# A two-layer graph network on one core: the first stage and the first scatter made one block

## The chip, the core and the metric

The kernel runs on one core of a Trainium2 chip. The metric is the device time of one execution in microseconds (us); lower is better. All times come from runs on the chip or from one profiled execution of the kernel before.

## What is computed

A graph with 1250 nodes of 512 features and 21,250 edges, sorted by target node, passes through two layers. The part that the change touches is the first layer:

```
h   = relu(layernorm(x))                                  # 1250 x 512
weight[r] = sum over b of w_comp[r, b] * bases[b]         # 32 relations, 8 bases
msg[e]    = (h[src[e]] @ weight[etype[e]]) * norm[e]
x   = x + segment_sum(msg, dst) + h_bias
```

The second layer takes `relu(layernorm(x))` through a two-layer perceptron on every edge and one on every node (`W1` to `W4`), sums the messages by target node and normalises. The change leaves that code as it is.

## The kernel before

The edges are padded to 168 tiles of 128 (`T`), one edge to a partition. Layer one does not multiply each message by its own matrix. It first builds, for every target node and each of the 8 bases, the weighted sum of the source rows: this is `G`, 4 blocks of 128 features x 8 bases x 1266 nodes, 40,512 columns of SBUF (`[P, KC, NB, NPAD]`). Then `apply_bases` multiplies `G` by the bases.

The order on each engine is written out by hand: every engine has its own program in a block, engines wait for each other through semaphores, and at a block's end all of them meet.

**First stage (lines 109 to 303, a block of its own).** The DMA queue of SyncE (SP) loads `dst_idx` and `x`; that of ScalarE (ACT) loads `src_idx`, `norm_sb`, `w_comp` and then the edge types, each repeated over 32 partitions (`etype_b`, 8 transfers, L296). VectorE (DVE) prepares the indices, takes the statistics of `x` (L233, L236), normalises (L241), and compares the types with the relation number of the partition, which gives the one-hot `type_hot` (L246, two instructions of 2688 columns). TensorE (PE) multiplies the one-hot by `w_comp`: 42 products of 32 columns (L278), each for four tiles of edges. DVE multiplies the result by the edge weights, which gives `coef` (L255): 8 coefficients an edge. ACT applies the relu (L303) and SP stores the rows as `h0_rows` in DRAM (L165). The tiles called `h` in the trace are `h0` in the code, and those called `l_ps` are `ps` of the scatter.

**Scatter (`scatter_layer0`, L340, the next block).** GpSimd (POOL) gathers the source rows of a tile from DRAM by an indirect DMA into one of 8 buffers (`rows`, L365); gather number 9 and each later one waits until PE has finished with the buffer (`mm_done`). DVE builds a tile's selection matrix `S` from target and coefficients (`build_s`, L380). PE multiplies rows and `S` (`products`, L373, four products of 128x128, each recorded as two passes) into one of 8 banks of PSUM. DVE adds the bank to the window of `G` that belongs to the tile (`add_to_g`, L393). Before the first add `G` is set to zero in three parts: DVE 15,192 columns (L446), ACT 15,192 (L410), POOL 10,128 behind its eighth gather (L369). The flag `wide` chooses a slower general form of the loop; here the loop of lines 448 to 461 runs, in groups of four tiles.

Of the kernel before, what the change touches and what calls it, by code (L numbers as in the profile page):

```python
# [25 lines left out]
P = 128  # L26
# [28 lines left out]
EPS = 1e-5  # L55

# [13 lines left out]
def gnn_kernel(nc, x, src_t, dst_t, dst_e, etype, norm_t, edge_attr, bases, w_comp, h_bias, w1, b1,  # L70
# [12 lines left out]
    with ExitStack() as whole:  # L83
# [25 lines left out]
        with ExitStack() as st:  # L109
            norm_sb = sbuf(st, "norm_sb", [P, T])  # L110
            wc = sbuf(st, "wc", [P, QT, NB])
            etype_b = sbuf(st, "etype_b", [P, CHUNKS, TCH * P], I32)
            type_hot = sbuf(st, "type_hot", [P, CHUNKS, TCH * P])
            rel_id_i = sbuf(st, "rel_id_i", [P, 1], I32)
            rel_id = sbuf(st, "rel_id", [P, 1])
            half_i = sbuf(st, "half_i", [P, 1], I32)
            half_f = sbuf(st, "half_f", [P, 1])
            ones = sbuf(st, "ones", [1, P])
            base_f = sbuf(st, "base_f", [1, T])
            off = sbuf(st, "off", [P, T])  # L120
            far = sbuf(st, "far", [P, 2])
            far1 = sbuf(st, "far1", [P, 1])
            wide_f = sbuf(st, "wide_f", [1, 2])
            stats = sbuf(st, "stats", [NP, NT, 6])
            mv = sbuf(st, "mv", [NP, NT, 2])
            std = sbuf(st, "std", [NP, NT])
            rstd = sbuf(st, "rstd", [NP, NT])
            eps = sbuf(st, "eps", [NP, 1])
            h0 = sbuf(st, "h0", [NP, NT, D])
            base_ps = psum(st, "base_ps", [P, 512])  # L130
            far_ps = psum(st, "far_ps", [P, 512])
            coef_ps = psum(st, "coef_ps", [P, CHUNKS, 2, 512])

            idx_in = sem(st, "idx_in")
            x_in = [sem(st, f"x_in{i}") for i in range(NT // 2)]
            type_in = [sem(st, f"type_in{i}") for i in range(CHUNKS)]
            made = sem(st, "made")
            pads = sem(st, "pads")
            consts = sem(st, "consts")
            base_done = sem(st, "base_done")  # L140
            base_at = sem(st, "base_at")
            check = sem(st, "check")
            far_t = sem(st, "far_t")
            flag_at = sem(st, "flag_at")
            hot = sem(st, "hot")
            coef_mm = sem(st, "coef_mm")
            wc_in = sem(st, "wc_in")
            stat = sem(st, "stat")
            std_at = sem(st, "std_at")
            norm_at = sem(st, "norm_at")  # L150
            h_at = sem(st, "h_at")
            h_out = sem(st, "h_out")
            with nc.Block() as block:
                @block.sync
                def _(eng):

                    eng.dma_start(dst_idx[:, :], dst_t).then_inc(idx_in, 16)
                    for i in range(NT // 2):
                        for own in NP_CUTS:
                            eng.dma_start(x1[own, 2 * i:2 * i + 2, :], x_v[own, 2 * i:2 * i + 2, :])\  # L160
                                .then_inc(x_in[i], 16)
                    for t in range(0, NT, 2):
                        eng.wait_ge(h_at, t + 2)
                        for own in NP_CUTS:
                            eng.dma_start(h0_v[own, t:t + 2, :], h0[own, t:t + 2, :]).then_inc(h_out, 16)  # L165
                    eng.wait_ge(h_out, 32 * (NT // 2))

                @block.gpsimd
                def _(eng):

                    eng.memset(ident[:, :], 0.0).then_inc(made, 1)
                    eng.wait_ge(made, 1)
                    eng.affine_select(out=ident[:, :], in_=ident[:, :], compare_op=ALU.not_equal,
                                      fill=1.0, base=0, pattern=[[-1, P]], channel_multiplier=1)\
                        .then_inc(made, 1)
                    eng.iota(iota[:, :], [[1, WN]], base=0, channel_multiplier=0,
                             allow_small_or_imprecise_dtypes=True).then_inc(made, 1)
                    eng.iota(rel_id_i[:, :], [[0, 1]], base=0, channel_multiplier=1).then_inc(made, 1)
                    eng.iota(half_i[:, :], [[0, 1]], base=0, channel_multiplier=1).then_inc(made, 1)

                @block.vector
                def _(eng):
                    eng.memset(ones[:, :], 1.0).then_inc(consts, 1)
                    eng.memset(dst_rel[:, T:T + ROWS], -1.0).then_inc(consts, 1)
                    eng.memset(coef[:, T:T + ROWS, :], 0.0).then_inc(consts, 1)
                    eng.memset(far[:, :], 0.0).then_inc(consts, 1)
                    eng.memset(eps[:, :], EPS).then_inc(consts, 1)
                    eng.memset(wc[:, :, :], 0.0).then_inc(consts, 1)
                    eng.wait_ge(idx_in, 48)

                    eng.tensor_scalar(dst_row[:, :], dst_idx[:, :], 0.0, None, ALU.max)\
                        .then_inc(base_done, 1)
                    eng.wait_ge(base_done, 1)
                    eng.tensor_copy(base_f[:, :], dst_row[0:1, :]).then_inc(base_done, 1)
                    eng.wait_ge(made, 5)
                    eng.tensor_scalar(rel_id_i[:, :], rel_id_i[:, :], R - 1, None, ALU.bitwise_and)\
                        .then_inc(base_done, 1)
                    eng.wait_ge(base_done, 3)
                    eng.tensor_copy(rel_id[:, :], rel_id_i[:, :]).then_inc(base_done, 1)
                    eng.tensor_scalar(half_i[:, :], half_i[:, :], 1, None, ALU.logical_shift_right)\  # L200
                        .then_inc(base_done, 1)
                    eng.wait_ge(base_done, 5)
                    eng.tensor_copy(half_f[:, :], half_i[:, :]).then_inc(base_done, 1)

                    eng.wait_ge(base_at, 1)
                    eng.tensor_tensor(dst_rel[:, 0:T], dst_idx[:, :], base_ps[:, 0:T], ALU.subtract)\
                        .then_inc(check, 1)
                    eng.wait_ge(base_done, 6)
                    eng.tensor_scalar(win_node[BR:BR + 2 * WN, :], base_ps[BR:BR + 2 * WN, 0:T],
                                      half_f[BR:BR + 2 * WN, :], -BR / 2, ALU.add, ALU.add)\  # L210
                        .then_inc(base_done, 1)
                    eng.wait_ge(check, 1)
                    eng.tensor_scalar(off[:, :], dst_rel[:, 0:T], -(WN - 1) / 2, None, ALU.add)\
                        .then_inc(check, 1)
                    eng.wait_ge(check, 2)
                    eng.tensor_tensor(off[:, :], off[:, :], off[:, :], ALU.mult).then_inc(check, 1)
                    eng.wait_ge(check, 3)
                    eng.wait_ge(consts, 5)
                    eng.reduce_max(far[:, 0:1], off[:, 0:FULL], axis=AX_X).then_inc(check, 1)
                    if REST:  # L220
                        eng.reduce_max(far[0:REST, 1:2], off[0:REST, FULL:FULL + 1], axis=AX_X)\
                            .then_inc(check, 1)
                    eng.wait_ge(check, 4 + (REST > 0))
                    eng.reduce_max(far1[:, :], far[:, :], axis=AX_X).then_inc(check, 1)
                    eng.wait_ge(far_t, 1)
                    eng.reduce_max(wide_f[:, 0:1], far_ps[0:1, 0:P], axis=AX_X).then_inc(flag_at, 1)
                    eng.wait_ge(flag_at, 1)
                    eng.tensor_scalar(wide[:, :], wide_f[:, 0:1], (WN / 2) ** 2, None, ALU.is_ge)\
                        .then_inc(flag_at, 1)

                    for t in range(NT):
                        eng.wait_ge(x_in[t // 2], 32)
                        eng.bn_stats(stats[:, t, :], x1[:, t, :]).then_inc(stat, 1)  # L233
                    for t in range(NT):
                        eng.wait_ge(stat, t + 1)
                        eng.bn_aggr(mv[:, t, :], stats[:, t, :]).then_inc(stat, 1)  # L236
                    eng.wait_ge(std_at, 1)
                    eng.reciprocal(rstd[:, :], std[:, :]).then_inc(norm_at, 1)
                    eng.wait_ge(norm_at, 1)
                    for t in range(NT):  # L240
# [1392 lines left out]
```

## Time and profile before

| | us |
|---|---|
| median of 3 runs (1550.8 to 1559.61) | 1555.49 |
| the profiled execution, its own time | 1553.5 |
| its span, first to last instruction | 1551.6 |
| PE busy | 1377.4 (89%) |
| DVE busy | 1007.4 (65%) |
| ACT busy | 859.2 (55%) |
| POOL busy | 496.4 (32%) |

The shares are means over stages that differ. In the page's 40 slices of 38.8 us each PE stands at 2 and 5 tenths in the first two and at 8 or 9 in most of the later ones. The first stage and the scatter are the first 279 us. Every engine waits at a block's end, so what ends those 279 us earlier or later moves all that follows. Rows are read as: start, duration, engine and line, operation, output<-input; in brackets the idle time of the engine before, and what ended it. "issue" is time in which the engine waited for nothing that the profile shows.

### The profile page before, as it was taken

How to read it: one execution, taken by the hardware profiler on the slowest of the kernel's cores; microseconds unless marked ns; L12 is line 12 of the kernel's file. 1: busy time of each engine (PE TensorE's matmuls, PEld its weight loads, DVE VectorE, ACT ScalarE, POOL GpSimd, SP SyncE). 2: the span in 40 equal slices, each digit the busy share in tenths (PEclk: the TensorE clock that was granted, in tenths of full speed). 3: DMA queues.
4: the chain of work that ended last, by engine and by line, in shares of the span. 5: the costliest groups of instructions: out<-in, count | busy, mean ns of one | idle time of the engine just before them, and what ended most of it. 6: DMA issues, size and time to landing. Idle time of an engine off the chain costs nothing. (4 is left out here: it accounts for less than half of the span.)

```text
span 1551.6 us, 24091 instructions
## 1 busy us (share of the span) xinstructions
PE 1377.4 (89%) x7439; PEld 1158.6 (75%) x7439; DVE 1007.4 (65%) x1828; ACT 859.2 (55%) x761; POOL 496.4 (32%) x513
## 2 busy tenths in 40 slices
PE   2598888799899695699999999999999999995994
PEld 2587777577677474588888888888888888884773
DVE  4587777544444663577777777777777777762346
ACT  1300000233233231698888888888888888883551
POOL 0577777300000103333333333333333333201520
PEclk9899999899999797899999999999999999995997
DMA  9377777222222335433333333333332233203002
GB/s 210 92 207 205 207 206 208 75 76 78 64 74 74 117 120 150 113 96 87 86 98 98 85 87 91 88 86 93 91 99 85 86 93 86 61 1 110 1 0 66
DMA packets 70939, 157.01 MB, mean 101 GB/s; under 512 B 12998, under 2 KB 18758, under 8 KB 70894
## 3 DMA queue, kind: packets, MB, share of 16 engines
q0 software_dynamic: 26880, 88.10, 19.9%
q1 hardware_dynamic: 37414, 64.42, 14.4%
q10 hardware_dynamic: 6600, 3.95, 1.4%
q8 instruction: 20, 0.33, 0.1%
q14 instruction: 25, 0.20, 0.0%
HBM read 143.56 MB, written 12.87 MB: 101 GB/s over the span
## 5 line engine op out<-in xcount | busy, mean ns | idle before, releaser
L1214 POOL DMA_INDIRECT X<-xa_rows,src_idx x168 | 161.8, 963 | 544.0 <-DVE U L1095 424.9
L934 PE MATMUL pz<-w_hi,h_hi 128*128 128x512 f32 x672 | 272.3, 405 | 0.0
L934 PE MATMUL pz<-w_hi,h_lo 128*128 128x512 f32 x672 | 263.6, 392 | 0.0
L934 PE MATMUL pz<-w_lo,h_hi 128*128 128x512 f32 x672 | 262.6, 391 | 0.0
L543 ACT ACTIVATE g_hi<-G 128x625 fp32r x64 | 46.6, 727 | 368.8 <-PEq L550 217.2
L373 PE MATMUL l_ps<-S,rows 128*128 128x128 f32 x1344 | 190.1, 289 | 38.6 <-DMA rows<-h_rows,src_idx 17.5
L373 PEld LDWEIGHTS l_ps<-S,rows 128*128 128x128 f32 x1344 | 166.6, 196 | 62.1 <-issue 40.0
L1095 DVE TENSOR_TENSOR U<-U,X 128x2048 f32<-128x2048 f32 x84 | 191.8, 2284 | 6.5 <-ACT U L1023 6.2
L365 POOL DMA_INDIRECT rows<-h_rows,src_idx x168 | 162.6, 968 | 99.0 <-PEq L416 48.3
L941 PEld LDWEIGHTS pg<-one,U 128*128 128x128 f32 x1344 | 174.3, 198 | 16.3 <-DVE U L1095 6.1
L941 PE MATMUL pg<-one,U 128*128 128x16 f32 x1344 | 164.8, 260 | 5.9 <-DVE U L1095 5.9
L1023 ACT ACTIVATE U<-U,quarter 128x2048 f32<-128x2048 f32 x84 | 168.4, 2005 | 0.5
L1100 DVE TENSOR_TENSOR h_lo<-pt,h_hi 128x512 fp32r<-128x512 f32 x168 | 115.8, 689 | 77.3 <-ACT h_hi L1030 56.8
L1108 DVE TENSOR_TENSOR X<-pz,b2b 128x512 f32<-128x512 f32 x168 | 114.9, 685 | 75.9 <-PE pz L934 75.3
L1019 ACT ACTIVATE U<-U 128x2048 f32<-128x2048 f32 x84 | 159.8, 1902 | 0.1
L1030 ACT ACTIVATE h_hi<-pt 128x512 fp32r<-128x512 f32 x168 | 98.5, 586 | 99.1 <-PE pz L934 52.2
L393 DVE TENSOR_TENSOR G<-G,l_ps 128x512 f32 x168 | 115.4, 687 | 53.5 <-PE l_ps L373 45.4
L934 PEld LDWEIGHTS pz<-w_hi,h_lo 128*128 128x128 f32 x672 | 126.2, 188 | 29.5
L934 PEld LDWEIGHTS pz<-w_lo,h_hi 128*128 128x128 f32 x672 | 126.9, 189 | 25.0
L934 PEld LDWEIGHTS pz<-w_hi,h_hi 128*128 128x128 f32 x672 | 126.7, 189 | 24.9 <-DVE h_lo L1100 0.4
L561 PE MATMUL b_ps<-wb_hi,g_hi 128*125 128x512 f32 x320 | 128.8, 403 | 14.8 <-DVE wb_lo L579 14.8
L576 DVE TENSOR_TENSOR g_lo<-G,g_hi 128x625 fp32r<-128x625 f32 x64 | 55.1, 860 | 129.4 <-ACT g_hi L543 126.9
(153 smaller groups left out, 2317.3 us busy)
## 6 DMA issues: line engine op xcount, KB each, us to landing
coef<-in_bases SPq DMA_DIRECT2D x64, 256.0 KB, 2.6
ea<-in_edge_attr SPq DMA_DIRECT2D x84, 128.0 KB, 2.6
wx<-xb_parts SPq DMA_DIRECT2D x168, 64.0 KB, 1.8
xb_parts<-parts_b SPq DMA_DIRECT2D x10, 448.0 KB
etype_b<-in_etype ACTq DMA_DIRECT2D x8, 336.0 KB, 12.7
rows<-h_rows,src_idx POOLq DMA_INDIRECT x168, 3.7
dst_b<-in_dst_e SPq DMA_DIRECT2D x42, 64.0 KB, 2.3
X<-xa_rows,src_idx POOLq DMA_INDIRECT x168, 3.7
```

The source lines that it names most:

```text
L365: eng.indirect_dma_start(rows[:, q, :], None, h0_rows, bass.IndirectOffsetOnAxis(ap=src_idx[:, t:t + 1], axis=0))\
L373: mm = eng.matmul(ps[:, bank, c * NB * WN:(c + 1) * NB * WN], rows[:, q, c * P:(c + 1) * P], S[:, q, :, :].rearrange("p b n -> p (b n)"), ...
L393: return eng.tensor_tensor(window, window, ps[:, bank, :].rearrange("p (m n) -> p m n", n=WN), ALU.add)
L561: mm = eng.matmul(ps[0:NP, k, :], g[:, s, cols], w[:, s, :], start=(m == 0 and n == 0), stop=(m == pieces - 1 and n == 2))
L934: mm = eng.matmul(pz2[:, k % 2, :], part[:, k % 2, c * P:(c + 1) * P], w[:, c, :], start=(n == 0), stop=(n == 3 * KC - 1))
L941: mm = eng.matmul(pg[:, k % 2, c * WN:(c + 1) * WN], U2[:, s, k * D + c * P:k * D + (c + 1) * P], one[:, s, k, :], start=True, stop=True)
L1019: eng.activation(u[:, d % 2, :], u[:, d % 2, :], ACT.Arctan).then_inc(done, 1)
L1023: eng.activation(u[:, d % 2, :], u[:, d % 2, :], ACT.Sin, bias=quarter[:, :], scale=-2.0)\
L1095: eng.tensor_tensor(u[:, d % 2, :], u[:, d % 2, :], z[:, d % 2, :], ALU.mult)\
L1100: eng.tensor_tensor(h_lo[:, k % 2, :], pt[:, k % 2, :], h_hi[:, k % 2, :].bitcast(F32), ALU.subtract).then_inc(lo_at, 1)
L1108: eng.tensor_tensor(X2[:, d % 2, k * D:(k + 1) * D], pz2[:, k % 2, :], b2b[:, :], ALU.add)\
L1214: eng.indirect_dma_start(X[:, s, k * D:(k + 1) * D], None, xa_rows, bass.IndirectOffsetOnAxis(ap=src_idx[:, t:t + 1], axis=0))\
```

## The change

The two blocks become one; the code of the first stage moves into `scatter_layer0`. Its temporaries, from `small` to `h0`, now lie in the same columns as `G`, at its upper end (from column `TEMP_AT` = 26,816 on), so parts of `G` can be set to zero only when the temporaries in them are no longer needed.

- The edge types are loaded once, on 4 partitions (`et`), not repeated over 32. DVE copies them to `et_r` (two copies of 4x2688); PE repeats them over the partitions by a product with a selection matrix, 11 times up to 512 columns into three PSUM banks (`broadcast`); DVE compares straight from PSUM, 11 instructions (`type_rows`). One of these stands ahead of the statistics, four between them, six behind the normalisation. The products with `w_comp` keep their 32 columns and follow the comparisons four at a time.
- `G` is set to zero in eight pieces: ACT columns 0 to 15,000 ahead of the standard deviation; POOL 15,000 to 26,816 in four pieces of 2954 behind the copies of the types; ACT 5120 columns (where `h0` was) once `h0_rows` is stored and 5376 (where the types were) behind the last broadcast; DVE 3200 behind the coefficients.
- The test for the general form is finished behind the normalisation. The gathers start when the flag is there and `h0_rows` is stored, without the meeting of all engines between the blocks.

```diff
-                    for c in range(CHUNKS):
-                        for q in range(QT):
-                            rows = etype_b[q * R:(q + 1) * R, c, :].rearrange("p (j e) -> p j e", e=P)
-                            eng.dma_start(rows, types[c, q].partition_broadcast(R))\
-                                .then_inc(type_in[c], 16)
...
-            if t == ROWS - 1:
-                eng.memset(zero_part(2), 0.0).then_inc(g_zero, 1)
...
+            eng.dma_start(et[:, :].rearrange("q (m e) -> q m e", e=P),
+                          etype.rearrange("(m q e) -> q m e", q=QT, e=P)).then_inc(type_in, 16)
...
+            eng.wait_ge(type_at, 3)
+            step = -(-(TEMP_AT - A_CUT) // 4)
+            for z in range(A_CUT, TEMP_AT, step):
+                eng.memset(flat[:, z:min(z + step, TEMP_AT)], 0.0).then_inc(g_zero, 1)
+            eng.wait_ge(flag_at, 2)
             general = eng.value_load(wide[0:1, 0:1], min_val=0, max_val=1)
+            eng.wait_ge(idx_in, 32)
+            eng.wait_ge(h_out, stored)
             with eng.If(general == 0):
                 gathers(eng, mm_done, 1)
...
+            def broadcast(n):
+                wait(eng, hot_at, n - TYPE_BANKS + 1)
+                cols = cols_of(n)
+                w = cols.stop - cols.start
+                eng.matmul(type_ps[:, n % TYPE_BANKS, 0:w], sel_r[:, :], et_r[:, cols],
+                           start=True, stop=True).then_inc(type_mm, 1)
...
+                    width = QT * NB
+                    mm = eng.matmul(coef_ps[:, 2 * c + h, first:first + width],
+                                    hot[:, n % 4, j * P:(j + 1) * P], wc[:, 0:width], start=True,
+                                    stop=True)
...
+            def type_rows(n):
+                cols = cols_of(n)
+                w = cols.stop - cols.start
+                eng.wait_ge(type_mm, n + 1)
+                wait(eng, coef_mm, (n - 3) * QT)
+                eng.tensor_scalar(hot[:, n % 4, 0:w], type_ps[:, n % TYPE_BANKS, 0:w], rel_id, None,
+                                  ALU.is_equal).then_inc(hot_at, 1)
...
             general = eng.value_load(wide[0:1, 0:1], min_val=0, max_val=1)
+            eng.memset(flat[:, TEMP_AT:ET_AT], 0.0).then_inc(g_zero, 1)
             with eng.If(general == 0):
                 starts = [eng.alloc_register(f"l0_start{k}") for k in range(TG)]
                 eng.sem_inc(added, BANKS)
                 for k in range(ROWS):
                     build_s(eng, k, k, dst_rel[:, k:k + 1]).then_inc(s_at, 1)
-                eng.memset(zero_part(0), 0.0).then_inc(g_zero, 1)
-                eng.wait_ge(g_zero, 3)
+                eng.wait_ge(g_zero, 8)
```

On POOL, between the start of the scatter and its last gather, the order before is:

```order
L399 TENSOR_LOAD wide
L399 ISA x2
L400 COMPARE_AND_BRANCH
L365 DMA rows<-h_rows,src_idx 128x512 [waits mm_done] x8
L369 MEMSET G 128x10128
L365 DMA rows<-h_rows,src_idx 128x512 [waits mm_done] x160
```

and now, from the end of the preparations on:

```order
L307 AFFINE_SELECT small<-small 4x128 [waits made]
L312 MEMSET G 128x2954 [waits type_at]
L312 MEMSET G 128x2954 x3
L314 TENSOR_LOAD wide [waits flag_at]
L314 ISA x2
L317 COMPARE_AND_BRANCH [waits h_out,idx_in]
L252 DMA rows<-h_rows,src_idx 128x512 [waits mm_done] x168
```

The filling of `G` has moved ahead of the first gather, and all 168 gathers stand in one row.

On DVE, from the normalisation to the scatter's loop, the order before is (`type_hot` is the one-hot, `S` the selection matrix):

```order
L241 TENSOR_SCALAR h<-x,mv,rstd 125x512 x9
L246 TENSOR_SCALAR type_hot<-etype_b,rel_id 128x2688 [waits type_in0]
L255 TENSOR_TENSOR coef<-coef_ps,norm_sb 128x512 [waits coef_mm]
L255 TENSOR_TENSOR coef<-coef_ps,norm_sb 128x160 [waits coef_mm]
L153 UNCONDITIONAL_BRANCH
L437 UNCONDITIONAL_BRANCH [waits barrier_Pool_Activation_PE_DVE_SP_release]
L440 TENSOR_LOAD wide
L380 SCALAR_TENSOR_TENSOR S<-iota,dst_rel,coef 128x128 x8
L446 MEMSET G 128x15192
L448 UNCONDITIONAL_BRANCH [waits g_zero]
```

and now, from the statistics on (`hot` is the one-hot, `l_ps` PSUM, `small` the temporaries):

```order
L418 BN_STATS small<-x 125x6 [waits x_in3] x2
L413 TENSOR_SCALAR hot<-l_ps,small 128x512 [waits coef_mm,type_mm]
L475 TENSOR_SCALAR h<-x,small 125x512 x9
L478 TENSOR_REDUCE small<-l_ps 1x1 [waits far_t]
L480 TENSOR_SCALAR wide<-small 1x1 [waits flag_at]
L413 TENSOR_SCALAR hot<-l_ps,small 128x512 [waits coef_mm,type_mm] x5
L493 TENSOR_TENSOR coef<-l_ps,small 128x512 [waits coef_mm,norm_in]
L500 TENSOR_LOAD wide [waits h_at,coef_at]
L501 MEMSET G 128x3200
L265 SCALAR_TENSOR_TENSOR S<-iota,dst_rel,coef 128x128 x8
L508 UNCONDITIONAL_BRANCH [waits g_zero]
```

The comparisons have come apart and lie on both sides of the statistics and the normalisation; the meeting of the engines is gone; DVE's share of the filling has shrunk and stands ahead of the selection matrices.

On PE the order before runs through 42 products in one go; now a broadcast stands behind each group of four while any is left. Two such groups (L368 are the products with `w_comp`, L350 the broadcasts):

```order
L368 MATMUL l_ps<-small,hot 128x32 [waits hot_at]
L368 MATMUL l_ps<-small,hot 128x32 x3
L350 MATMUL l_ps<-et_r,sel_r 128x512 [waits hot_at]
L379 MATMUL l_ps<-ident,small 1x128 [waits made,check]
L350 MATMUL l_ps<-et_r,sel_r 128x256 [waits hot_at]
L382 TENSOR_LOAD wide [waits flag_at]
L384 COMPARE_AND_BRANCH [waits coef_at]
```

PE takes up the scatter's loop only behind all products and DVE's last multiplication (`coef_at`).

## Rows read from the trace of the kernel before

**Rows 1.** Stretch, length, busy us (count) of PE, PEld, DVE, ACT, POOL, PEclk, DMA, GB/s.
```profile
150.00:200.00 50.00, 44.03 (x314) 37.75 (x312) 36.42 (x79) 0.00 (x0) 37.92 (x40) 1.00 0.73 206
```

**Rows 2.** The gathers' line: count, duration ns min/median/max, first and last start, landing.
```profile
L365 POOL DMA_INDIRECT rows<-h_rows,src_idx x168: 952/957/1118, 50.0 to 271.0; - x168
...
DMA to landing us min/median/max: 3.4/3.7/4.8
```

**Rows 3.** Timeline from the end of the first stage to the first adds.
```profile
49.93 2.25 DVE L380 SCALAR_TENSOR_TENSOR S<-iota,dst_rel,coef 128x128 f32<-128x128 f32 x8 [1.05 <-issue]
...
55.29 12.72 DVE L446 MEMSET G<- 128x15192 f32 x1 [3.12 <-issue]
55.31 0.96 POOL L365 DMA_INDIRECT rows<-h_rows,src_idx  x1 [0.30 <-issue]
...
60.06 8.55 POOL L369 MEMSET G<- 128x10128 f32 x1
...
68.77 0.96 POOL L365 DMA_INDIRECT rows<-h_rows,src_idx  x1 [0.17 <-issue]
...
72.57 0.96 POOL L365 DMA_INDIRECT rows<-h_rows,src_idx  x1 [0.31 <-issue]
```

**Rows 4.** Timeline of the first stage.
```profile
4.53 0.25 DVE L191 TENSOR_SCALAR dst_row<-dst_idx 128x168 int32<-128x168 int32 x1 [3.42 <-DMA norm_sb<-in_norm_t]
...
6.06 0.33 DVE L206 TENSOR_TENSOR dst_rel<-dst_idx,base_ps 128x168 f32<-128x168 int32 x1 [0.52 <-PE base_ps L266]
...
8.52 0.28 DVE L226 TENSOR_REDUCE wide_f<-far_ps 1x1 f32<-1x128 f32 x1 [0.46 <-PE far_ps L271]
...
8.91 3.64 DVE L233 BATCH_NORM_STATS2 stats<-x 125x6 f32<-125x512 f32 x6
...
17.91 0.76 DVE L236 BATCH_NORM_AGGREGATE mv<-stats 125x2 f32<-125x6 f32 x10
21.46 1.28 ACT L299 ACT_TABLE_LOAD   x1 [21.46 <-issue]
...
23.34 4.66 DVE L241 TENSOR_SCALAR h<-x,mv,rstd 125x512 f32<-125x512 f32 x10
23.93 5.31 ACT L303 ACTIVATE h<-h 125x512 f32<-125x512 f32 x10 [0.86 <-DVE h L241]
```

**Rows 5.** DMA issues of the stage: size, median us to landing.
```profile
etype_b<-in_etype ACTq DMA_DIRECT2D x8, 336.0 KB, 12.7
...
dst_idx<-in_dst_t SPq DMA_DIRECT2D x1, 84.0 KB, 2.5
```

**Rows 6.** Groups by line and shape: count | busy us, mean ns.
```profile
L246 DVE TENSOR_SCALAR type_hot<-etype_b,rel_id 128x2688 f32<-128x2688 int32 x2 | 3.1, 1612 | 0.0
L718 DVE CAST pad_b<-rows_b 16x1024 fp32r<-16x1024 f32 x1 | 0.7, 682 | 0.0
L689 DVE COPY rows_a<-ab_ps 125x512 f32<-125x512 f32 x10 | 6.9, 689 | 13.8 <-PE ab_ps L798 13.7
L278 PE MATMUL coef_ps<-wc,type_hot 128*128 128x32 f32 x84 | 18.1, 401 | 21.2 <-DVE type_hot L246 21.2
L934 PE MATMUL pz<-w_hi,h_hi 128*128 128x512 f32 x672 | 272.3, 405 | 0.0
L410 ACT ACTIVATE G<-zero 128x15192 f32<-128x15192 f32 x1 | 12.9, 12862 | 19.7 <-DVE zero L439 19.7
```

**Rows 7.** The tile products (L373): stretch, length, PE busy (passes), PEld, PEclk, DMA, GB/s.
```profile
53.00:56.00 3.00, 2.25 (x10) 2.28 (x11) 1.00 0.69 188
56.00:60.00 4.00, 3.80 (x24) 3.61 (x22) 1.00 0.76 205
73.00:76.00 3.00, 2.75 (x13) 2.75 (x14) 0.50 0.74 193
80.00:84.00 4.00, 4.00 (x39) 4.00 (x37) 1.00 0.75 207
```

**Rows 8.** Waits of SP's queue: for what, us in total, times, longest.
```profile
SPq L153 <- DMA h_rows<-h: 3.3, 1, 3.3
```

More of the change, by code:

```diff
@@ L306, in gnn_kernel @@
+            sbuf(st, "g_head", [P, TEMP_AT])
+            small = sbuf(st, "small", [P, 1024])
+            hot = sbuf(st, "hot", [P, 4, 512])
+            sel_r = sbuf(st, "sel_r", [QT, P], F32R)
+            with ExitStack() as types:
+                et = sbuf(types, "et", [QT, TQ * P], I32)
+            et_r = sbuf(st, "et_r", [QT, TQ * P], F32R)
+            h0 = sbuf(st, "h0", [NP, NT, D])
+            first_parts = (small, hot, sel_r, et, et_r, h0)
         with ExitStack() as st:
@@ L337, in gnn_kernel, with scatter_layer0, temp @@
                          beta, out_v)
-def scatter_layer0(nc, st, sbuf, psum, sem, G, h0_rows, src_idx, dst_idx, dst_row, dst_rel, coef,
-                   iota, wide):
+def scatter_layer0(nc, st, sbuf, psum, sem, G, first_parts, x1, src_idx, dst_idx, dst_row,
+                   dst_rel, win_node, coef, iota, ident, wide, src_t, dst_t, norm_t, etype, w_comp, x_v, h0_v, h0_rows):
     rows = sbuf(st, "rows", [P, ROWS, D])
     S = sbuf(st, "S", [P, ROWS, NB, WN])
-    ps = psum(st, "l0_ps", [P, BANKS, KC * NB * WN])
+    zero = sbuf(st, "zero", [P, 1])
+    node = sbuf(st, "l0_node", [P, 1])
+    small, hot, sel_r, et, et_r, h0 = first_parts
+    flat = G[:, :, :, :].rearrange("p c b n -> p (c b n)")
+    HOTS = -(-TQ // QT)
+    TYPE_BANKS = 3
+    EARLY = 5
+    def temp(at, n, parts=P):
+        return small[0:parts, at:at + n]
+    at = 0
+    norm_sb = temp(at, T)
+    off = temp(at + T, T)
+    base_f = temp(at + 2 * T, T, 1)
+    at += 3 * T
+    wc = temp(at, P)
+    at += P
+    ones = temp(at, P, 1)
+    at += P
+    sel = temp(at, P, QT)
+    at += P
+    stats = temp(at, NT * 6, NP).rearrange("p (t k) -> p t k", k=6)
+    at += NT * 6
+    mv = temp(at, NT * 2, NP).rearrange("p (t k) -> p t k", k=2)
+    at += NT * 2
+    std = temp(at, NT, NP)
+    rstd = temp(at + NT, NT, NP)
+    eps = temp(at + 2 * NT, 1, NP)
+    at += 2 * NT + 1
+    rel_id_i = temp(at, 1).bitcast(I32)
+    rel_id = temp(at + 1, 1)
+    half_i = temp(at + 2, 1).bitcast(I32)
+    half_f = temp(at + 3, 1)
+    far = temp(at + 4, 2)
+    far1 = temp(at + 6, 1)
+    wide_f = temp(at + 7, 1, 1)
+    ps = psum(st, "l0_ps", [P, BANKS, 512])
+    base_ps = ps[:, 0, :]
+    far_ps = ps[:, 0, P + 128:512]
+    type_ps = ps[:, 1:1 + TYPE_BANKS, :]
+    coef_ps = ps[:, 4:8, :]
+    idx_in = sem(st, "idx_in")
+    norm_in = sem(st, "norm_in")
+    x_in = [sem(st, f"x_in{i}") for i in range(NT // 2)]
+    type_in = sem(st, "type_in")
+    made = sem(st, "made")
+    consts = sem(st, "consts")
+    base_done = sem(st, "base_done")
+    base_at = sem(st, "base_at")
+    check = sem(st, "check")
+    far_t = sem(st, "far_t")
+    flag_at = sem(st, "flag_at")
+    type_at = sem(st, "type_at")
+    type_mm = sem(st, "type_mm")
+    hot_at = sem(st, "hot_at")
+    coef_mm = sem(st, "coef_mm")
+    coef_at = sem(st, "coef_at")
+    wc_in = sem(st, "wc_in")
+    stat = sem(st, "stat")
+    std_at = sem(st, "std_at")
+    norm_at = sem(st, "norm_at")
+    h_at = sem(st, "h_at")
+    h_out = sem(st, "h_out")
@@ L397, in _ @@
         @block.gpsimd
         def _(eng):
+            eng.memset(ident[:, :], 0.0).then_inc(made, 1)
+            eng.wait_ge(made, 1)
+            eng.affine_select(out=ident[:, :], in_=ident[:, :], compare_op=ALU.not_equal,
+                              fill=1.0, base=0, pattern=[[-1, P]], channel_multiplier=1)\
+                .then_inc(made, 1)
+            eng.iota(iota[:, :], [[1, WN]], base=0, channel_multiplier=0,
+                     allow_small_or_imprecise_dtypes=True).then_inc(made, 1)
@@ L406, in _ @@
         def _(eng):
-            eng.wait_ge(zero_at, 1)
-            part = zero_part(1)
-            n = part.shape[1]
-            eng.activation(part, zero[:, :].to_broadcast([P, n]), ACT.Copy).then_inc(g_zero, 1)
+            eng.dma_start(src_idx[:, :], src_t).then_inc(idx_in, 16)
+            eng.dma_start(norm_sb, norm_t).then_inc(norm_in, 16)
+            eng.wait_ge(consts, 6)
+            for q in range(QT):
+                eng.dma_start(wc[q * R:(q + 1) * R, q * NB:(q + 1) * NB], w_comp).then_inc(wc_in, 16)
@@ new lines, in _ @@
+            eng.wait_ge(zero_at, 1)
+            eng.activation(flat[:, 0:A_CUT], zero[:, :].to_broadcast([P, A_CUT]), ACT.Copy)\
+                .then_inc(g_zero, 1)
+            eng.wait_ge(stat, 2 * NT)
+            eng.activation(std, mv[:, :, 1:2].squeeze(2), ACT.Sqrt, bias=eps).then_inc(std_at, 1)
+            for t in range(NT):
+                eng.wait_ge(norm_at, 2 + t)
+                eng.activation(h0[:, t, :], h0[:, t, :], ACT.Relu).then_inc(h_at, 1)
+            eng.wait_ge(h_out, stored)
@@ new lines, in _ @@
+            eng.wait_ge(check, 4 + (REST > 0))
+            eng.reduce_max(far1, far, axis=AX_X).then_inc(check, 1)
+            for t in range(NT):
+                if t % 2 == 0 and 0 < t // 2 < EARLY:
+                    type_rows(t // 2)
+                statistics(t)
+            for t in range(NT):
+                eng.wait_ge(stat, t + 1)
+                eng.bn_aggr(mv[:, t, :], stats[:, t, :]).then_inc(stat, 1)
+            eng.wait_ge(std_at, 1)
+            eng.reciprocal(rstd, std).then_inc(norm_at, 1)
@@ new lines, in _ @@
+            type_rows(EARLY)
+            type_rows(EARLY + 1)
+            for n in range(EARLY + 2, HOTS):
+                type_rows(n)
+            eng.wait_ge(norm_in, 16)
+            for c in range(CHUNKS):
+                for h in range(2):
+                    g0, g1 = (0, HALF) if h == 0 else (HALF, TCH)
+                    t0 = (c * TCH + g0) * QT
+                    n = (g1 - g0) * QT
+                    eng.wait_ge(coef_mm, c * TCH + g1)
+                    eng.tensor_tensor(
+                        coef[:, t0:t0 + n, :],
+                        coef_ps[:, 2 * c + h, 0:n * NB].rearrange("p (t b) -> p t b", b=NB),
+                        norm_sb[:, t0:t0 + n].unsqueeze(2).to_broadcast([P, n, NB]),
+                        ALU.mult).then_inc(coef_at, 1)
```

301 lines of the change are left out of this document (118 added, 183 removed).

## The prediction

> **What bounds the kernel now.** I read the busy times by stretch first. In the middle of the scatter POOL issues 40 gathers in 50 us, 37.92 us of it busy, DVE 36.42 [rows 1]. Second, the line of the gathers: 168 of them, the first at 50.0, the last at 271.0 [rows 2]. Third, the timeline around their start [rows 3], where the reader should see two things. Between two gathers POOL has 0.30 us of "issue" and nothing else, and 37.92 + 40 x 0.30 = 49.9: in the loop it has no time left, and the loop runs at its pace, some 1.265 us a tile. And there is one long gap: eight gathers go out from 50.0 to 60.0, POOL then fills its part of `G` for 8.55 us, and gather nine goes out at 68.77. From there nothing holds POOL up: (271.0 - 68.77) / 159 = 1.272 us a tile. The end of the scatter is therefore the time of gather nine plus a fixed 210 us, and the change is worth as many microseconds as it brings gather nine (and the few behind it) forward.
>
> Behind 50.0 stands the first stage, whose last step are the 42 products with `w_comp`, 18.1 us in a row. In the joined block POOL has no filling left behind gather eight, so gather nine waits for the first tile's product, and that for the coefficients. I follow that chain.
>
> **The change part by part.**
>
> *DVE up to the statistics.* Its first index instruction waited until 4.53 for `norm_sb` [rows 4]. Now it waits for the two index tiles only; `dst_idx`, issued at 0.7, lands 2.5 later [rows 5], so at 3.25. The six small instructions took 1.0 (4.53 to 6.06 less a wait of 0.52); with the copy of the selection matrix 1.15: 4.4. The types, second in SP's queue, should land by 4.5. Two copies of 4x2688 follow. No row shows one; the ends are 1.61 for the old comparison of the same width [rows 6] and 2.45 at the normalisation's 4.66 us for 10 x 512 columns [rows 4]. I take the copy to fp32r on 16 partitions, 682 ns for 1024 [rows 6], the nearest in kind: 1.8 each, so 8.1. The base and range checks took 2.0 (6.06 to 8.52 less the wait of 0.46) [rows 4]: 10.1. The flag's last steps, 0.4, move behind the normalisation.
>
> *Comparisons.* 512 columns from PSUM: between 0.47 (the normalisation, from SBUF) [rows 4] and 0.69 (the copy from PSUM, L689) [rows 6]; I take 0.69 for its source, and 0.05 for the wait. One comes ahead of the statistics, four between them: 5 x 0.74 = 3.7. The ten statistics cost 3.64 / 6 x 10 = 6.1 and the aggregation 0.65 behind the last [rows 4]. So 10.1 + 3.7 + 6.1 + 0.65 = 20.5, where before it was 18.7. For `x` there is no more wait: the repeated types, eight transfers of 336 KB that took 12.7 each [rows 5], are gone from beside it.
>
> *Standard deviation.* Before, ACT's table load began only at 21.46 [rows 4], behind the issue of those eight transfers. Now ACT issues six small ones (to about 3.5), loads a table (1.28), fills 15,000 columns at 12.86 / 15,192 us [rows 6], 12.7, and loads the next table: free at 18.8, ahead of 20.5. Root and reciprocal then cost 0.7: normalisation from 21.2 (before 23.34), to 25.8; the flag to 26.3.
>
> *Coefficients.* The sixth comparison is done at 27.0. PE has made 20 of its 42 products by then, hidden beside the statistics. The other 22 at 18.1 / 42 = 0.43 [rows 6] are 9.5; DVE's comparisons (0.74 for each four, PE 1.7) hide beside them; three broadcasts stand between them on PE, two of 512 columns at up to 0.41 (L934's mean [rows 6]) and one of 256, 1.0 together, and the last multiplication adds 0.4: 37.9. Before, this point came at 48.1.
>
> *To gather nine.* Flag load and branch 1.05, as before [rows 3]; DVE's fill of 3200 columns at 12.72 / 15,192 [rows 3], 2.7; the first `S` 0.3: PE's first tile begins at 42.0. Its eight passes cost 2.25 / 10 = 0.225 each in the first stretch of tile products [rows 7], which is the pace of the half clock (0.21 where the granted clock reads 0.50) and not of the full one (0.10 at 1.00); the clock column reads 1.00 there, and I go by the passes. So 1.8 a tile, later 1.3 (24 passes in 3.80): gather nine at 43.8, tile four done and gather twelve out at 48.7. From then on POOL's pace rules. Gather twelve was at 72.57 [rows 3]: 72.57 - 48.7 = **23.9 us** earlier.
>
> *What hides, and at what price.* The relu ends 5.9 behind the normalisation's start, at 27.1; with two issues and 2.5 to 3.3 to land [rows 5, 8] `h0_rows` is stored by 31, and POOL could send gather nine at 31 + 8 x 1.265 = 41.1, 2.7 ahead of need. POOL's four pieces (11,816 columns, 10.0 us at its 8.55 / 10,128 [rows 3]) lie between 8 and 18, where it has nothing else. ACT's last two (4.3 and 4.6) end near 40; DVE's first add comes at 44 or later. Each would cost its excess over these only.
>
> *A stall.* DVE stood 3.12 us before its fill with nothing to wait for, eight instructions behind a branch [rows 3]. If that comes again behind the eighth `S` it falls on the first add, which has some 2 us of slack (gather 17 needs tile 9, that the second `S` round); ahead of the first `S` it costs all 3.1. I put 1.0 into the sum, with both ends, 0 and 3.1, kept for the range.
>
> *Sum.* 23.9 - 1.0 = 22.9 off the profiled execution's own 1553.5 gives 1530.6. That execution was 2.0 below the median of the three runs (1555.49), so I state 1532.5 as a median. The rest of the program is the same code in the same order: nothing there.
>
> *A rule against it, weighed.* While DVE filled `G` from 55.29 to 68.01, POOL's gathers beside it kept 0.96 us, and POOL's own fill ran beside it from 60.06 [rows 3]. The Trainium skill's page "SBUF — State Buffer", section "SBUF: two separate sides", says that VectorE and GpSimd share a port pair as an exclusive lock, held for a whole instruction, so that the other blocks. By that rule POOL's pieces would stop a two-port DVE instruction. These rows show no blocking between two fills; they do not show a DVE instruction that reads SBUF beside a POOL fill. By the row the sum stays; by the rule it is the second rival.
>
> **The rivals.**
> 1. *PE rises to the full clock early.* The broadcasts of 512 columns keep it busier than 32-column products alone, whose 0.215 a pass is the half clock's pace. At 0.10 to 0.12 a pass the 22 products cost 5 less: 1527.5. Against it: 18 us of them in a row left the pace unchanged, and PE waits between groups.
> 2. *The lock.* An instruction of DVE's checks, which read SBUF, is held until POOL ends a piece of 2954 columns: up to 2.5 us, and as much again if DVE's fill holds back a gather: 1535 to 1537.5. Against it: DVE's fill and POOL's ran side by side.
> 3. *A longer front.* Copies at the upper end (+1.3), the stall in full (+2.1), all four first tiles at half clock (+0.5), 0.2 at each of 11 hand-overs of DVE and PE (+2.2): 6 more, 1538.5. For it: many small waits on two engines, none of which the old trace shows.
> 4. *The gain is eaten in the loop, or more.* If PE stays at the half clock behind the joined start, a tile takes 8 x 0.22 = 1.78, 0.51 above POOL's pace, and PE sets the loop. From tile 45 (23 / 0.51) on the kernel is slower than before; over all 168 tiles it would be 86 - 23 = 63 us slower, 1618. With 15 to 45 such tiles the time lies within 1541 and 1555, the change thus not doing what it says. Against it: from 73 to 84 us the granted clock rose from 0.50 to 1.00 within some 8 us of steady tiles [rows 7], as it must again here.
>
> **How the numbers follow.** The forecast has 0.61, rival 1 0.10, rival 2 0.08, rival 3 0.10, rival 4 within no change 0.06 and slower 0.05. The forecast's own bounds are 1526 to 1539 (stall, copies, comparisons 0.47 to 0.74, 2 us between runs). To hold 8 in 10 with rivals 1 to 3 and the spread of the runs I take 1524 to 1545. A measurement of this kernel can tell about 0.5% (7.8 us) from no change: faster 0.88 (the forecast and rivals 1 to 3, less 0.01 at the edge), same 0.07, slower 0.05.
>
> **What would show it.** Right: gather nine near 44 and gather twelve near 49, then 1.27 a tile, the last gather near 248; statistics ended near 20.5, coefficients near 38, no idle time at the first add for `g_zero`. Rival 1: coefficient products of 0.25 us. Rival 2: idle DVE under POOL's pieces that ends with one of them. Rival 3: DVE idle before its comparisons, waiting for PE. Rival 4: tile products of 1.8 us beyond 60 us. The forecast is wrong if gather nine is set by the store of `h0_rows` or by a fill of `G`, or if the loop's pace no longer is POOL's.

## The result, and the profile after

The median went from 1551.33 us (before, five runs, 1550.80 to 1559.61, three of them those of the table) to 1540.16 us (five runs, 1538.23 to 1542.11): ratio 0.9914, 95% interval 0.9890 to 0.9939. That is faster, by 9 to 17 us. It lies inside the stated range, 7.7 above the stated 1532.5, and the gain is about half of what the sum said. The profiled span fell from 1551.6 to 1538.4, by 13.2.

The gathers' line of the changed kernel answers to [rows 2] (count, duration ns, first and last start, then what POOL waited for before it):

```profile
L252 POOL DMA_INDIRECT rows<-h_rows,src_idx x168: 952/957/3402, 42.6 to 257.7; - x168
...
  issue: 26.2, 86
  PE l_ps L258: 24.7, 81
  PEq L385: 22.0, 1
```

The last gather came 13.3 us earlier (271.0 to 257.7), which is the whole gain of the span. The timeline from the coefficients to the ninth gather answers to [rows 3]:

```profile
36.10 4.47 ACT L338 ACTIVATE G<-zero 128x5120 f32<-128x5120 f32 x1 [6.27 <-DMA h_rows<-h]
...
41.71 0.33 DVE L493 TENSOR_TENSOR coef<-l_ps,small 128x160 f32<-128x160 f32 x1 [1.44 <-PE l_ps L368]
42.57 1.12 POOL L252 DMA_INDIRECT rows<-h_rows,src_idx  x1 [21.95 <-PEq L385]
43.70 2.73 DVE L501 MEMSET G<- 128x3200 f32 x1 [1.66 <-issue]
43.99 3.40 POOL L252 DMA_INDIRECT rows<-h_rows,src_idx  x1 [0.30 <-issue]
46.34 2.06 DVE L265 SCALAR_TENSOR_TENSOR S<-iota,dst_rel,coef 128x128 f32<-128x128 f32 x8
46.62 1.78 PEld L258 LDWEIGHTS l_ps<-S,rows 128*128 128x128 f32 x8 [5.08 <-DVE S L265]
...
55.31 0.96 POOL L252 DMA_INDIRECT rows<-h_rows,src_idx  x1 [0.31 <-PE l_ps L258]
```

Three things are to be seen. ACT's first waiting piece shows that `h0_rows` was stored by 36.10, yet the first gather went out at 42.57, 0.5 behind the last coefficients; the releaser named is line 385 of PE's queue. The second gather took 3.40 us, not 0.96, and ended 0.96, a whole gather's time, behind the end of DVE's fill (43.70 + 2.73 = 46.43). Gather nine came at 55.31, long after the first tile's product (its last weight load ended at 48.40): it was the ninth of an unbroken row, which without the 2.44 of the long gather has (55.31 - 42.57 - 2.44) / 8 = 1.29 each. From there the pace is the old one, (257.7 - 55.3) / 159 = 1.273.

The first stage after (answering to [rows 4]):

```profile
7.38 3.02 DVE L443 CAST et_r<-et 4x2688 fp32r<-4x2688 int32 x2 [2.83 <-DMA et<-in_etype]
...
10.45 10.16 POOL L312 MEMSET G<- 128x2954 f32 x4 [7.83 <-DVE et_r L443]
...
11.75 1.36 DVE L453 TENSOR_SCALAR small<-dst_rel 128x168 f32<-128x168 f32 x1
...
23.94 4.65 DVE L475 TENSOR_SCALAR h<-x,small 125x512 f32<-125x512 f32 x10
...
25.70 7.59 SPq L288 DMA_DIRECT2D h_rows<-h  x10
```

DVE waited 2.83 for the types. Its first range check took 1.36 (0.25 before), and ended (13.11) 0.12 behind the end of POOL's first piece (10.45 + 10.16 / 4 = 12.99). The normalisation began at 23.94, later than before (23.34).

### The profile page after: what moved, and what is told of

It is laid out like the page before. It is cut to its first block and busy times, and to the rows that moved or that the text cites. A ratio compares the mean times of both kernels' runs of the same rounds, so it can differ in the third digit from the quotient of the medians.

```text
span 1538.4 us, 24128 instructions
## 1 busy us (share of the span) xinstructions
PE 1386.4 (90%) x7450; PEld 1161.9 (76%) x7450; DVE 1006.0 (65%) x1840; ACT 869.5 (57%) x764; POOL 501.6 (33%) x519
```

## The experiments

The theory after the result: gather one is released by PE, not by the stored rows. Each gather waits for a count in `mm_done`, which says that a buffer is free; the first eight counts are an opening credit that PE gives itself, `eng.sem_inc(mm_done, ROWS)` (line 385), and in the joined block this stands behind PE's wait for the coefficients. To that come two holds between DVE and POOL: POOL's pieces hold DVE's check, DVE's fill holds a gather. The rival: the gathers were late for POOL's own reasons (flag, branch, stored rows), and the long gather belongs to the first gathers behind a branch. All edits are to the changed kernel unless said otherwise.

**PE's credit early.**
```diff
+            eng.sem_inc(mm_done, ROWS)
             eng.wait_ge(base_done, 2)
...
             with eng.If(general == 0):
-                eng.sem_inc(mm_done, ROWS)
```


> Edit: PE adds its first 8 to mm_done at the very start of its program, not behind the coefficients. Theory (the first gather waited for that credit: it started at 42.57, coefficients ready at 42.04, rows stored at 36.10): first gather at 36.3 to 37, gather nine set by the first tile's product (ends 48.7 in the changed kernel), so at 48.5 to 50 instead of 55.31, last gather near 251 instead of 257.7, time 5 to 6.5 us below the changed kernel, near 1534. Rival (POOL's own branch, the flag or the store of the rows set the first gather): first gather stays near 42.6, no change of time.

Measured: 1536.15 us, ratio to before 0.9893 (0.9877 to 0.9910). This interval overlaps that of the changed kernel, so the trace decides. The first gather starts at 38.01, released by the store of the rows, and gather nine at 50.58:
```profile
37.08 4.47 ACT L338 ACTIVATE G<-zero 128x5120 f32<-128x5120 f32 x1 [6.93 <-DMA h_rows<-h]
...
38.01 1.12 POOL L252 DMA_INDIRECT rows<-h_rows,src_idx  x1 [17.08 <-DMA h_rows<-h]
...
43.22 0.95 POOL L252 DMA_INDIRECT rows<-h_rows,src_idx  x1 [0.30 <-issue]
44.01 2.73 DVE L501 MEMSET G<- 128x3200 f32 x1 [1.66 <-issue]
44.48 3.23 POOL L252 DMA_INDIRECT rows<-h_rows,src_idx  x1 [0.30 <-issue]
...
50.58 0.96 POOL L252 DMA_INDIRECT rows<-h_rows,src_idx  x1 [0.30 <-issue]
```
The theory stands: the credit held the gathers. The gain is less than the 5 to 6.5 us expected, since one gather is still held. It is now the sixth and again ends 0.97 behind the fill's end, so it does not belong to the branch. Nor did the fill wait for a gather: it began while the fifth was still running (to 44.17), with the same 1.66 of idle time before it as in the changed kernel.

**DVE's 3200 columns filled by ACT.**
```diff
+            eng.wait_ge(coef_at, 2 * CHUNKS)
+            eng.activation(flat[:, TEMP_AT:ET_AT], zero[:, :].to_broadcast([P, ET_AT - TEMP_AT]), ACT.Copy)\
+                .then_inc(g_zero, 1)
...
-            eng.memset(flat[:, TEMP_AT:ET_AT], 0.0).then_inc(g_zero, 1)
```


> Edit: the 3200 columns of G that DVE fills behind the coefficients are filled by ACT behind its last piece; DVE goes straight to the selection matrices. Theory (DVE's fill and a gather's issue hold each other up: the fill began at 43.70 when gather one ended, gather two took 3.40 us and ended 0.96 behind the fill's end): gather two takes 0.96, gather nine at 52.9 instead of 55.31, time 2.4 us below the changed kernel. Rival (the 3.40 us belong to POOL, as the first gathers behind a branch): gather two keeps 3.4 us, gather nine stays at 55.3, no change.

Measured: 1537.91 us, 0.9897 (0.9880 to 0.9914), 2.25 below the changed kernel's median; the intervals overlap, so the trace decides. No gather takes over 1.12, and gather nine comes 10.3 behind the first (45.36 to 55.62), where it was 12.7. Gather nine is no earlier than in the changed kernel only because DVE's check took longer in this execution:
```profile
12.05 3.85 DVE L456 TENSOR_SCALAR small<-dst_rel 128x168 f32<-128x168 f32 x1
```
That is one more of POOL's pieces, 2.5 us more than in the profile of the changed kernel.

**POOL's fill in one piece.**
```diff
-            step = -(-(TEMP_AT - A_CUT) // 4)
+            step = TEMP_AT - A_CUT
...
-                eng.wait_ge(g_zero, 8)
+                eng.wait_ge(g_zero, 5)
...
```


> Edit: POOL fills its 11,816 columns in one piece instead of four. Theory (an exclusive lock: DVE's first range check, 1.36 us instead of 0.25, ended 0.12 behind POOL's first piece): the check now ends behind the whole fill, near 20.7 instead of 13.1, and coefficients, gather nine and the end come 7.6 us later, near 1548. Rival (the check was slow for another reason, fills do not block): it ends near 13.1 as before and the time stays.

Measured: 1546.81 us, 0.9957 (0.9941 to 0.9974), 6.7 above the changed kernel.
```profile
10.60 9.95 POOL L312 MEMSET G<- 128x11816 f32 x1 [7.97 <-DVE et_r L443]
...
11.89 8.74 DVE L453 TENSOR_SCALAR small<-dst_rel 128x168 f32<-128x168 f32 x1
```
The check ends at 20.63, 0.08 behind POOL's fill at 20.55, and everything after it moves by 7.5: the first gather from 42.57 to 50.08. So a fill of POOL holds this check to its end: this is shown.

**All later comparisons behind the normalisation.**
```diff
-    EARLY = 5
+    EARLY = 1
...
-                if n == 2:
+                if n == 0:
```


> Edit: the four comparisons between the statistics move behind the normalisation, so ten stand there and one ahead (the transpose for the general-form flag moves up behind the first group of products, since it must not wait for them). Theory (gathers wait for the coefficients): normalisation starts 2.9 us earlier, near 21; coefficients 9 us later, near 51; first gather behind them near 51.5, gather nine near 64, time 8 to 9 us above the changed kernel, near 1548. Rival (the gathers wait for the stored rows): first gather 3 us earlier, time 3 us lower.

Measured: 1547.92 us, 0.9962 (0.9949 to 0.9976). The rows were stored by 36.10, exactly as in the changed kernel (the check again met two pieces, so the normalisation began at 23.80 and not near 21), but the coefficients were ready at 52.12 and the first gather went out at 52.65:
```profile
36.10 4.47 ACT L338 ACTIVATE G<-zero 128x5120 f32<-128x5120 f32 x1 [6.42 <-DMA h_rows<-h]
...
51.80 0.32 DVE L493 TENSOR_TENSOR coef<-l_ps,small 128x160 f32<-128x160 f32 x1 [1.44 <-PE l_ps L368]
52.65 1.12 POOL L252 DMA_INDIRECT rows<-h_rows,src_idx  x1 [32.05 <-PEq L385]
```
The stored rows did not set the first gather; the coefficients did. Making four comparisons early is worth some 8 us.

**Credit early and fill on ACT** (both edits above).

> Edit: both, PE's credit at the start of its program and the 3200 columns filled by ACT instead of DVE. If the two costs are separate they add: no gather over 1.2 us, first gather at 36 to 39 (stored rows), gather nine ten us behind it, at 46.5 to 49, last gather near 248 to 251, time 8 to 9 us below the changed kernel's 1540, near 1532. Rival (the second cost hides behind the first tile's product once the gathers start early): no more than with the credit alone, 1536.

Measured: 1531.91 us, 0.9867 (0.9851 to 0.9884). First gather 37.43, gather nine 47.83, last 249.8, no gather over 1.12. Neither cost hides behind the other. In the traces gather nine comes 7.5 earlier (55.31 to 47.83), against 4.7 with the credit alone and a row shorter by 2.4 with the fill alone. By the medians it is 8.25 together, against 4.0 and 2.25 alone; the 2 us between are within the spread of the runs (1533.81 to 1538.10 with the credit, 1536.41 to 1541.26 with the fill).

**POOL's pieces behind the checks** (on top of it).
```diff
-            eng.wait_ge(type_at, 3)
+            eng.wait_ge(check, 5 + (REST > 0))
             step = -(-(TEMP_AT - A_CUT) // 4)
```


> Edit: as before it (credit early, fill on ACT), and POOL's four pieces wait until DVE's range checks are done. Theory (the first check is held by one or two of POOL's pieces, 1.36 or 3.86 us instead of 0.25): the check takes 0.25; POOL's pieces end near 22, before the normalisation at 22.8; rows stored, first gather and end 1.1 us (against a run with one piece of wait) to 3.6 us (two pieces) earlier, and the runs lie closer together; near 1530. Rival (the wait is repaid elsewhere, as by the normalisation held under the last piece): no change.

Measured: 1532.36 us, 0.9871 (0.9855 to 0.9888). In the trace it does what was expected:
```profile
11.76 0.24 DVE L456 TENSOR_SCALAR small<-dst_rel 128x168 f32<-128x168 f32 x1
...
22.82 4.65 DVE L478 TENSOR_SCALAR h<-x,small 125x512 f32<-125x512 f32 x10
```
The normalisation began 0.95 earlier than in the run before it (23.77), gather nine 1.2 earlier (46.65). The medians do not tell the two apart, and the runs lie no closer together; a gain of 1 us is less than they can show. So the hold of the check is shown by the one-piece run, and its removal by the trace alone.

**The types ahead in SP's queue** (on top of it: the two transfers change places).
```diff
-            eng.dma_start(dst_idx[:, :], dst_t).then_inc(idx_in, 16)
             eng.dma_start(et[:, :].rearrange("q (m e) -> q m e", e=P),
                           etype.rearrange("(m q e) -> q m e", q=QT, e=P)).then_inc(type_in, 16)
+            eng.dma_start(dst_idx[:, :], dst_t).then_inc(idx_in, 16)
```


> Edit: as before it, and the types' transfer stands ahead of the index tile's in SP's queue. The types landed at 7.3, 6.1 us behind their issue, and DVE waited 2.83 for them. If their place in the queue sets that: they land up to 3 us earlier, everything to the last gather 2 to 3 us earlier, near 1528. If their own 168 pieces on 4 partitions beside the other transfers set it: they land within 1 us of 7.3 and the time stays within 1 us.

Measured: 1532.05 us, 0.9870 (0.9854 to 0.9887), no change. Now the index tile is late and DVE waits for it until 7.26:
```profile
7.26 0.25 DVE L431 TENSOR_SCALAR dst_row<-dst_idx 128x168 int32<-128x168 int32 x1 [5.97 <-DMA dst_idx<-in_dst_t]
```
The wait has moved to the transfer that stands second. That the types' many small pieces on four partitions hold up what follows them is likely, but was not measured apart.

**Products with `w_comp` 128 columns wide.**
```diff
-                    width = QT * NB
+                    width = min(P, 512 - first)
```


> Edit: from the changed kernel, the products with w_comp are 128 columns wide (96 of them zeros that later products overwrite; at a bank's end fewer). At 32 columns a pass takes 0.22, the pace of the tile products at a granted clock of 0.50. Rival 1 of the prediction (PE rises to the full clock if it is kept busier): the late products take 0.12 a pass, coefficients 4 to 6 us earlier, time 4 to 6 below 1540. Otherwise (the pace is that of the load of the one-hot, or the clock stays): 0.22 a pass and no change.

Measured: 1537.93 us, 0.9910 (0.9893 to 0.9927): the interval holds the changed kernel's ratio, and the 4 to 6 us that rival 1 would have given did not come. The last 20 passes in the changed kernel, then here:
```profile
37.20 4.34 PEld L368 LDWEIGHTS l_ps<-small,hot 128*128 128x128 f32 x20 [0.23 <-issue]
```
```profile
37.46 2.87 PEld L368 LDWEIGHTS l_ps<-small,hot 128*128 128x128 f32 x20 [0.22 <-issue]
```
0.217 a pass became 0.144 on average; the groups before kept 1.78 for eight. The coefficients came 1.2 earlier. So the pace can rise, as rival 1 had it, but late and by little; with all edits together (the last run below) the same 20 passes took 4.34 again. The granted-clock column reads 1.00 in both, whatever the pace, and does not help here.

**Where a fill of DVE holds a gather.** In the kernel before, DVE's fill held no gather [rows 3]. Three runs asked why. First, the fill behind the selection matrices, as it stood there:
```diff
-            eng.memset(flat[:, TEMP_AT:ET_AT], 0.0).then_inc(g_zero, 1)
...
                     build_s(eng, k, k, dst_rel[:, k:k + 1]).then_inc(s_at, 1)
+                eng.memset(flat[:, TEMP_AT:ET_AT], 0.0).then_inc(g_zero, 1)
```


> Edit: from the changed kernel, DVE's fill of 3200 columns stands behind the eight selection matrices, as DVE's fill did in the kernel before. Theory (a fill of DVE and a gather's issue exclude each other wherever they meet): the fill starts in a gap between two gathers near 46, the next gather ends 0.96 behind the fill's end, so takes some 3.4 us, and gather nine stays at 55.3. Rival (only what stands right behind the branch is slow; in the kernel before no gather beside the fill was longer than 0.96): all gathers from the second on take 0.96 to 1.1, gather nine at 52.9.

One run, 1538.39. No gather over 1.12; the fill ran from 48.50 beside three of them:
```profile
47.74 0.97 POOL L252 DMA_INDIRECT rows<-h_rows,src_idx  x1 [0.30 <-issue]
48.50 2.73 DVE L506 MEMSET G<- 128x3200 f32 x1 [0.61 <-issue]
48.70 10.05 PEld L258 LDWEIGHTS l_ps<-S,rows 128*128 128x128 f32 x64 [4.67 <-DVE S L265]
...
49.02 0.95 POOL L252 DMA_INDIRECT rows<-h_rows,src_idx  x1 [0.30 <-issue]
50.27 0.95 POOL L252 DMA_INDIRECT rows<-h_rows,src_idx  x1 [0.30 <-issue]
```
So the theory that a fill of DVE and a gather exclude each other wherever they meet is wrong. Second, in the kernel before, a fill as short as the new one:
```diff
-        cuts = [0, KC * NB * 3 // 8, KC * NB * 3 // 4, KC * NB]
+        cuts = [0, 3200, KC * NB * 3 // 4 * NPAD, KC * NB * NPAD]
...
```


> Edit: in the kernel before, DVE fills 3200 columns instead of 15,192 and ACT fills 27,184 instead of 15,192. In the kernel before the gathers beside DVE's long fill kept 0.96 us. If the length of the fill decides (a short one excludes gathers, a long one does not): one gather near 55 to 58 takes up to 3.4 us, and POOL's fill and gather nine come up to 2.4 later than 68.8. If the circumstances of the kernel before decide: gathers keep 0.96, gather nine stays at 68.8; the first add waits for ACT until 72, the end is within 1 us of the kernel before.

One run, 1551.93. The gathers beside the fill kept 0.96, and gather nine came at 68.51:
```profile
52.55 2.73 DVE L445 MEMSET G<- 128x3200 f32 x1 [0.61 <-issue]
53.44 4.27 PEld L373 LDWEIGHTS l_ps<-S,rows 128*128 128x128 f32 x24 [6.06 <-issue]
53.47 4.43 PE L373 MATMUL l_ps<-S,rows 128*128 128x128 f32 x24 [5.95 <-DMA rows<-h_rows,src_idx]
53.80 0.96 POOL L365 DMA_INDIRECT rows<-h_rows,src_idx  x1 [0.30 <-issue]
```
So the length of the fill does not decide. Third, the fill behind the branch but ahead of the selection matrices:
```diff
-            eng.memset(flat[:, TEMP_AT:ET_AT], 0.0).then_inc(g_zero, 1)
             with eng.If(general == 0):
...
+                eng.memset(flat[:, TEMP_AT:ET_AT], 0.0).then_inc(g_zero, 1)
                 for k in range(ROWS):
```


> Edit: from the changed kernel, DVE's fill of 3200 columns stands behind the branch of the flag but still ahead of the selection matrices. The fill held a gather up in each run where it stood between the flag's load and the branch, and in none where it stood behind the selection matrices. If the branch behind the fill matters: no gather over 1.2 us, gather nine 10.2 us behind the first. If what precedes it matters (no selection matrix before it): one gather takes up to 3.4 us again, gather nine 12.7 behind the first.

One run, 1538.32. The gather is held again:
```profile
43.72 2.73 DVE L504 MEMSET G<- 128x3200 f32 x1 [1.85 <-issue]
43.82 3.60 POOL L252 DMA_INDIRECT rows<-h_rows,src_idx  x1 [0.30 <-issue]
```
In all six profiles in which DVE's fill comes ahead of the selection matrices (the changed kernel, credit early, one piece, comparisons behind, wide products, and this one) a gather ends 0.96 to 0.98 behind it. In the three in which it comes behind them (the fill moved there, the kernel before, the short fill there) none does. The order is not the only difference: in those three PE had begun the tile products (at 48.70, 53.72 and 53.44) before the first gather that starts under the fill, and in the six PE stood idle until the fill was over. No run parts the two, and why a gather is held stays open.

**All edits together** (credit early, fill on ACT, checks ahead of POOL's pieces, wide products).

> Edit: credit early, fill on ACT, checks ahead of POOL's pieces, and the products 128 columns wide. If the coefficients still bound gather nine, the 1.4 us that the wide products gave the coefficients come off: gather nine near 45.3, time near 1531. If the store of the rows and POOL's own eight gathers bound it: gather nine stays near 46.5 and the time at 1532.

Measured: 1530.71 us, ratio to before 0.9851 (0.9831 to 0.9872), the lowest median, though its interval overlaps those of the three kernels at 1532. First gather 35.87, gather nine 46.11, last 248.4. Gather nine is the ninth of an unbroken row behind the stored rows, and POOL bounds it.

## Why the prediction was half right

*What bounds the kernel, and the pace: right.* The end moved with gather nine, (271.0 - 257.7) against 68.77 - 55.31 = 13.5, and the loop kept 1.273.

*The number: partly luck.* Gather twelve went out at 59.12, which is 13.4 earlier than before and not 23.9. The measured 1540.16 lies outside the forecast's own bounds (1526 to 1539), and inside the stated range only because that was widened for rivals 1 to 3 and the spread of the runs. Neither the forecast nor a rival had the largest single cause, the credit.

*The step that failed* is in "What hides, and at what price": "`h0_rows` is stored by 31, and POOL could send gather nine at 31 + 8 x 1.265 = 41.1, 2.7 ahead of need". It took the store as the only thing that gather one waits for. The listing of POOL's order had `[waits mm_done]` on all 168 gathers, and the count's first eight come from PE behind `coef_at`. So the eight gathers, 10.1 us by that sum, which I laid beside the coefficients came behind them. Moving that one line gave 4.0 us by the medians and brought gather nine from 55.31 to 50.58.

*The store itself* was mis-sized: 36.1, not 31. The normalisation began 2.7 later. The rest is SP's ten issues, 7.59 us in all: they ended (33.29) 3.5 behind the last relu (29.83), where I had counted two issues behind it. The old trace had it: there the ten took 7.36, from 25.10 on. The DMA engines were busy for 0.92 of the stretch from 26.4 to 34.

*Terms of the chain.* First tile 46.6 instead of 42.0, made up of: types landed at 7.3, not 4.5 (+2.8; their copies were 1.5 each, not 1.8, -0.6); the first check 1.36, not 0.25 (+1.1, in other executions +3.6); comparisons at 0.65 between starts instead of 0.74 (-0.5), so the normalisation at 23.9, not 21.2. Then the products: a group of four and its broadcast took 2.56 (29.71, 32.28, 34.84), not 1.72 + 0.41, because PE stood 0.44 behind each broadcast ("issue"); coefficients at 42.0, not 37.9. The fill began 1.66 behind the last coefficients, not 1.05.

*The stall* was in the sum at 1.0, with 0 and 3.1 as its ends and no cause named but a branch eight instructions before. It came back in another size. Behind the same eight selection matrices DVE stood 3.12 us before a fill of 15,192 columns [rows 3] and 0.61 before one of 3200, in the kernel before and in the changed one alike (the rows at 52.55 and 48.50 above). That is 0.19 to 0.21 ns a column each time, and the 1.66 above is 0.61 over 1.05. So the idle time goes with the length of the fill; that it is part of the fill itself is likely, but not shown.

*The rule that I weighed* is rival 2, and it came true in part. I set the row of two fills side by side against the Trainium skill's page "SBUF — State Buffer", section "SBUF: two separate sides", and left the lock out of the sum. The check beside POOL's fill behaves as that page says of the lock: 1.36 us with four pieces, 8.74 with one, and released within 0.12. This hold cost 1.1 to 3.6, and that of the gather 2.4. The page limits the lock to VectorE instructions in a two-port mode or, against a GpSimd instruction that reads SBUF, with two inputs there. A fill has no input, and no row here shows its mode. If such a fill takes the lock, the gathers in the kernel before and behind the selection matrices should have been held too, and if it does not, the six should not have been. So the rule does not explain the gathers.

*The other rivals.* Rival 3 (a longer front) came near in size, 4.6 of its 6, through the types, the held check and PE's 0.44 behind each broadcast. Rival 1 did not come: the last products took 0.217 a pass; wide products brought it in part, once. Rival 4 did not come: from 50 to 54 us a pass of the tile products took 0.21 (19 in 4.00), which is the pace that [rows 7] has at a granted clock of 0.50, and from 54 to 58 it took 0.12 (31 in 3.79), while the column reads 1.00 in both stretches. The rival's lower bound is 1540.2 by its own sum (1532.5 + 15 x 0.51), not 1541, so the measured time touches it by chance.

## What to carry to other kernels

When two blocks are joined, go through every semaphore that an engine gives as an opening credit: a credit that cost nothing at a block's start is late wherever it now stands behind a wait. Work that is moved ahead of a queue pays only if nothing else on the path opens that queue later. A fill on GpSimd that meets a short VectorE check like the one here is best cut into pieces, or put behind the check if it has time there. A fill on VectorE beside gathers can hold one of them, and is best given to an engine that is free, here ScalarE.

## What the runs showed of the hardware that was not expected

- A VectorE instruction of 0.24 us on 168 columns waits for the end of a GpSimd fill that runs when it starts: 1.36, 3.86 or 8.74 us, with pieces of 2.5 (one or two of them) and of 9.95. Not every instruction is held: the statistics, which read SBUF, took 0.68 us beside the same fill, as before (0.67), and the comparisons from PSUM 0.74, with the fill and after it.
- A VectorE fill holds a GpSimd gather to its end (six profiles) or not at all (three, above). What stands ahead of the fill on VectorE differs between them, and so does whether PE is at work; which of the two matters is not known.
- VectorE stands idle ahead of its own fill, and longer ahead of a longer one: 0.61 us for 3200 columns, 3.12 for 15,192, with nothing to wait for.
- An 84 KB transfer on 4 partitions landed about 6 us behind its issue, where the index tile of the same size on 128 partitions took 2.7. With their places changed the index tile took 6.0; whichever of the two stood second was the one that DVE waited for.
